# 192 channels as one strip of 128 and two half strips of 64, products between stencil quads, spreads issued from two queues

**Trace summary.** How to read it: one execution, slowest core, us unless ns; L and a number is a source line. 1 busy time by engine, 2 the same in 40 slices (tenths; PEclk the granted TensorE clock), 3 DMA queues, 4 the chain that set the end, 5 groups by cost and what they waited for, 6 DMA issues and landing times. The chain is left out here.

```text
span 9279.6 us, 144768 instructions
## 1 busy us (share of the span) xinstructions
PE 8037.3 (87%) x52902; PEld 4535.8 (49%) x52902; DVE 2987.8 (32%) x5097; ACT 2479.5 (27%) x4942; POOL 0.2 (0%) x4
## 2 busy tenths in 40 slices
PE   0499999999999999999999999998886598876787
PEld 0255555555555555555555555555222366554222
DVE  7422222222222222222222222222002676762444
ACT  0122222222222232222222223222222344442000
POOL 0000000000000000000000000000000000000000
PEclk9999999999999999999999999999887799997888
DMA  8688788878878878887887887886775344442999
GB/s 341 190 189 189 174 190 189 189 170 189 189 181 189 188 172 190 189 187 177 189 189 181 188 189 175 190 189 158 203 200 140 73 102 109 110 91 73 310 341 335
DMA packets 1243264, 1718.66 MB, mean 185 GB/s; under 512 B 189757, under 2 KB 1112942, under 8 KB 1191630
## 3 DMA queue, kind: packets, MB, share of 16 engines
q1 hardware_dynamic: 1224526, 1588.85, 71.2%
q10 hardware_dynamic: 18432, 125.84, 3.7%
HBM read 601.40 MB, written 293.86 MB: 96 GB/s over the span
## 5 line engine op out<-in xcount | busy, mean ns | idle before, releaser
L412 PE MATMUL ps_cv<-pa,mats 64*64 64x260 f32 x33792 | 2167.4, 386 | 249.0 <-DVE gq L586 177.7
L392 PE MATMUL ps_in<-xs,wcur 96*128 96x512 f32 x4096 | 1917.4, 619 | 27.3 <-DVE bcur L622 26.6
L412 PEld LDWEIGHTS ps_cv<-pa,mats 64*64 64x64 f32 x33792 | 1312.3, 134 | 1138.3 <-issue 892.0
L430 PE MATMUL ps_out<-gp,wout 128*96 128x256 f32 x8448 | 1825.9, 377 | 0.0
L430 PEld LDWEIGHTS ps_out<-gp,wout 128*96 128x96 f32 x8448 | 1365.8, 164 | 493.3 <-issue 66.0
L586 DVE TENSOR_TENSOR gq<-ps_cv,gq 128x260 f32<-128x260 f32 (+1 forms) x2176 | 802.7, 410 | 2278.2 <-PE ps_cv L412 2211.1
L499 ACT ACTIVATE gq<-ps_cv 128x260 f32<-128x260 f32 (+1 forms) x2176 | 703.2, 375 | 3060.2 <-PE ps_cv L412 3054.7
L392 PEld LDWEIGHTS ps_in<-xs,wcur 96*128 96x128 f32 x4096 | 751.3, 188 | 1070.4 <-issue 1070.4
L611 DVE TENSOR_TENSOR xr<-ps_out,xr 96x512 f32<-96x512 f32 x528 | 356.2, 676 | 2298.2 <-PE ps_out L430 2298.2
L477 ACT ACTIVATE ha<-ps_in,bcur 128x512 f32<-128x512 f32 x1024 | 703.5, 687 | 1093.9 <-PE ps_in L392 1093.9
L828 PE MATMUL ps_o<-oc,w 96*96 96x512 f32 x1024 | 539.2, 688 | 142.6 <-DMA oc<-cat_scratch 110.3
(11 more groups left out here) (132 smaller groups left out, 3357.1 us busy)
## 6 DMA issues: line engine op xcount, KB each, us to landing
pa<-ha SPq DMA_DIRECT2D x2048, 130.0 KB, 3.6
gp<-gq SPq DMA_DIRECT2D x2048, 130.0 KB, 3.9
pa<-ha SPq DMA_DIRECT2D x2048, 129.5 KB, 3.4
st_x<-x SPq DMA_DIRECT2D x32, 3072.0 KB, 9.9
xs<-x SPq DMA_DIRECT2D x128, 768.0 KB, 5.8
yin<-y_scratch SPq DMA_DIRECT2D x64, 1536.0 KB, 9.3
oy<-y_scratch SPq DMA_DIRECT2D x64, 1536.0 KB, 14.7
out<-oo ACTq DMA_DIRECT2D x64, 1536.0 KB, 14.0
```

Of the source, the lines that this page charges most:

```text
L392: mm = nc.tensor.matmul(ps_in[ry][:].rearrange("p (f r w) -> p f r w", f=2, w=PC), wcur[:, h, 2 * side + c, :], v, start=(h == 0), stop=(h ...
L412: mm = nc.tensor.matmul(ps_cv[side][i][Q * j:Q * j + Q, 0:n], mats[Q * i:Q * i + Q, dr, 8 * k + u, :], pa[Q * i:Q * i + Q, k, u, dr * W:dr ...
L430: mm = nc.tensor.matmul(ps_out[i % 2][:, lo * n:(lo + 1) * n].rearrange("p (r w) -> p r w", w=PC), wout[:, a, m * HALF:(m + 1) * HALF], v, ...
```

**Old kernel.**

| what | value |
|---|---|
| time, median of 3 runs | 9262.37 us (9261.06 to 9266.12) |
| profiled execution, its own time | 9282.25 us |
| its span in the trace | 9279.6 us |
| TensorE matmul busy | 8037.3 us, 87% of the span |
| TensorE weight load busy | 4535.8 us, 49% |
| VectorE busy | 2987.8 us, 32% |
| ScalarE busy | 2479.5 us, 27% |
| sync engine's queue, share of the 16 DMA engines' span | 71.2% |
| mean DMA rate | 185 GB/s |
| DMA share, 3000 to 3105 us | 0.88 at 190 GB/s |
| TensorE busy, granted clock, 3000 to 3105 us | 101.28 us, 1.00 |
| latest-ending chain | 5% of the span: loads of y in the last stage |

**Task.**

```
x = x + conv0(group_norm(x))        # x: 8 x 192 x 128 x 128
x = x + conv1(group_norm(x))

def conv0(x):                       # "layer 0"
    h = 1x1 product, 192 -> 510 channels
    h = per 2x2 patch and channel: irfft2(rfft2(patch) * fft_w)
    d = 3x3 depthwise convolution, 510 -> 1020 channels
    g = gelu(d[:510]) * d[510:]
    return 1x1 product, 510 -> 192 channels

def conv1(x):                       # "layer 1"
    x1 = 1x1 product, 192 -> 48 channels
    ... fractional and plain Fourier transforms of 32 of the 48 planes, small mixes ...
    return 1x1 product, 48 -> 192 channels
```

**Change tried.**

1. In `layer0` the channels lie as 128 partitions and, for the other 64 channels, as two half strips of pixels, one on partitions 0 to 63 and one on 64 to 127. A product is, for each of 2 pixel halves, one matmul with 128 contraction rows, then one with 64 rows from the strip's half. A projection has three parts: two with 128 output channels and one whose two pixel halves go to output partitions 0 to 63 and 64 to 127. Loads, residual loads and stores are three DMAs each instead of one.
2. The products of step t+1 stand one by one behind the four quads of conv(t) of half 0, the parts of project(t-1) behind the quads of half 1.
3. The sync engine's queue issues 4 of a spread's 8 DMAs, ScalarE's queue the other 4 (`spread_right`), in ScalarE's program order.
4. `layer1_in` puts the two pixel halves of a block on output partitions 0 to 47 and 64 to 111, in 2 instead of 4 activations per block. Its loads of y stay as they are; its stores are four per block instead of two.
5. The coefficient stages follow the new layout.

The new core of it:

```diff
@@ sync queue
-                        for dc in range(2):
-                            n = UNIT - 1 + dc
-                            for f in range(4):
-                                sp.dma_start(pa[4 * dc + f:P:8, k, :, SLOT - n:SLOT], ha[:, k, f, 0:n]).then_inc(pa_in[k], 16)
+                        for f in range(4):
+                            sp.dma_start(pa[f:P:8, k, :, W + 1:SLOT], ha[:, k, f, 0:UNIT - 1]).then_inc(pa_in[k], 16)
@@ TensorE
-                def product(b, t, q, c):
-                    pe.wait_ge(xs_in[q], b * (8 * T) + (t - q) * 8 + 16)
-                    for side in range(2):
-                        for ry in range(2):
-                            pe.wait_ge(hat_done, b * (8 * T) + (t * 8 + (4 * c + 2 * side + ry - 1)) + SEED)
-                            for h in range(2):
-                                v = xs[q][:, h, :].rearrange("c (r two w rx) -> c two rx r w", two=2, rx=2, w=PC)[:, ry]
-                                mm = nc.tensor.matmul(ps_in[ry][:].rearrange("p (f r w) -> p f r w", f=2, w=PC), wcur[:, h, 2 * side + c, :], v, start=(h == 0), stop=(h == 1))
-                            mm.then_inc(prod_done, 1)
+                def product(b, t, q, k):
+                    if k == 0:
+                        pe.wait_ge(xs_in[q], b * (24 * T) + (t - q) * 24 + 48)
+                    pe.wait_ge(hat_done, b * (4 * T) + (t * 4 + 2 * (k % 2) + k // 2) + SEED)
+                    out = [ps_in[h][:].rearrange("p (r rx w) -> p r rx w", rx=2, w=PC) for h in range(2)]
+                    for h in range(2):
+                        v = xs[q][:, h * HPIX:(h + 1) * HPIX].rearrange("c (r w rx) -> c r rx w", rx=2, w=PC)
+                        nc.tensor.matmul(out[h], wcur[:, 0, k, :], v, start=True, stop=False, skip_group_check=True)
+                    for h in range(2):
+                        v = xs[q][Q * h:Q * h + Q, PIX:XW].rearrange("c (r w rx) -> c r rx w", rx=2, w=PC)
+                        mm = nc.tensor.matmul(out[h], wcur[Q * h:Q * h + Q, 1, k, :], v, start=False, stop=True, skip_group_check=True)
+                    mm.then_inc(prod_done, 1)
...
+                def project(b, t, q, part, tail=False):
...
+                    rows = 1 if tail else 4
+                    n = rows * PC
+                    for lo in range(2):
+                        for a in range(4):
+                            for h in ((0,) if tail else (0, 1)) if part == 2 else (part,):
+                                v = gp[q][:, a].rearrange("p (qy qx) (r w) -> p qx r qy w", qy=2, w=W)[:, 1 - lo, 2 * h:2 * h + 2, :, lo:lo + PC]
...
+                                at = slice(Q * h, Q * h + Q) if part == 2 else slice(0, P)
+                                mm = nc.tensor.matmul(out[at, lo * n:(lo + 1) * n].rearrange("p (r qy w) -> p r qy w", qy=1 if tail else 2, w=PC),
+                                                      wout[:, a, P:P + Q] if part == 2 else wout[:, a, 0:P], v, start=(a == 0), stop=(a == 3), skip_group_check=True)
+                    mm.then_inc(out_done, 1)
...
-                        conv(b, t, 0)
...
-                        if more:
-                            product(b, t + 1, 1 - q, 0)
-                        if not static(t, 0):
-                            project(b, t - 1, 1 - q)
-                        conv(b, t, 1)
-                        if more:
-                            product(b, t + 1, 1 - q, 1)
+                        for quad in range(4):
+                            conv(b, t, 0, quad)
+                            if more:
+                                product(b, t + 1, 1 - q, (0, 2, 1, 3)[quad])
+                        for quad in range(4):
+                            conv(b, t, 1, quad)
+                            if quad < 3 and not static(t, 0):
+                                project(b, t - 1, 1 - q, quad)
@@ ScalarE
+                def spread_right(b, t, c):
+                    for side in range(2):
+                        k = 2 * side + c
+                        act.wait_ge(hat_done, b * (4 * T) + t * 4 + (2 * c + side + 1 + SEED))
+                        act.sem_inc(act_turn, 1)
+                        if not static(t, 0):
+                            act.wait_ge(edge_done[c], b * (T + 1) + t + (1 + SEED))
+                        for f in range(4):
+                            act.dma_start(pa[4 + f:P:8, k, :, W:SLOT], ha[:, k, f, :]).then_inc(pa_in[k], 16)
...
-                        for c in range(2):
-                            gelu(b, t, c)
-                            edge(b, t + 1, c)
-                            if not (last and static(t, T - 1)):
-                                evacuate(b, t + 1, c)
+                        for quad in range(4):
+                            gelu(b, t, 0, quad)
+                            if quad == 3:
+                                edge(b, t + 1, 0)
+                            if more:
+                                evacuate(b, t + 1, (0, 2, 1, 3)[quad])
+                        if more:
+                            spread_right(b, t + 1, 0)
+                        for quad in range(4):
+                            gelu(b, t, 1, quad)
+                        edge(b, t + 1, 1)
+                        if more:
+                            spread_right(b, t + 1, 1)
@@ layer1_in, TensorE
-                            for c in range(4):
-                                pe.wait_ge(z_done, b * (4 * per) + (i * 8 + 4 * q + c - 3) + SEED)
+                            for c in range(2):
+                                p = ps[2 * q + c]
+                                pe.wait_ge(z_done, b * (2 * per) + (i * 4 + 2 * q + c - 3) + SEED)
                                 for h in range(2):
-                                    mm = nc.tensor.matmul(ps[c][:], w1cur[:, h, :], yin[q][:, h, c * 512:(c + 1) * 512], start=(h == 0), stop=(h == 1))
+                                    for at, lo in ((0, 0), (HI, half)):
+                                        mm = nc.tensor.matmul(p[at:at + C1, :], w1cur[:, h, :], yin[q][:, h, lo + c * 512:lo + (c + 1) * 512],
+                                                              start=(h == 0), stop=(h == 1), skip_group_check=True)
                                 mm.then_inc(mm1, 1)
```

More of the change, by code:

```diff
@@ L128, in _, with norm_coefficients @@
                 nc.scalar.activation(std[:], var[:], ACT.Sqrt).then_inc(root, 1)
-def norm_coefficients(nc, name, agg, gavg, rstd, negmr, nb, eps):
+def norm_coefficients(nc, agg, same, rstd, negmr, nb, eps):
     with ExitStack() as ctx:
[L134 to L143, removed]
-        with nc.Block() as block:
+        dev = ctx.enter_context(nc.sbuf_tensor("norm1_dev", [P, 2, nb], F32))
+        sq = ctx.enter_context(nc.sbuf_tensor("norm1_sq", [P, 2, nb], F32))
+        var = ctx.enter_context(nc.sbuf_tensor("norm1_var", [HALF, 2, nb], F32))
+        std = ctx.enter_context(nc.sbuf_tensor("norm1_std", [HALF, 2, nb], F32))
+        gf = ctx.enter_context(nc.sbuf_tensor("norm1_gf", [P, 2, nb], F32))
+        gm = ctx.enter_context(nc.sbuf_tensor("norm1_gm", [HALF, 2, nb, 2], F32))
+        ps0 = [ctx.enter_context(nc.psum_tensor(f"norm1_ps0{j}", [P, 2 * nb], F32)) for j in range(2)]
+        ps1 = [ctx.enter_context(nc.psum_tensor(f"norm1_ps1{j}", [HALF, 2 * nb], F32)) for j in range(2)]
+        ps2 = [ctx.enter_context(nc.psum_tensor(f"norm1_ps2{j}", [HALF, nb], F32)) for j in range(2)]
+        v = ctx.enter_context(nc.semaphore("norm1_v"))
+        mm = ctx.enter_context(nc.semaphore("norm1_mm"))
+        root = ctx.enter_context(nc.semaphore("norm1_root"))
+        with nc.Block() as block:
+            @block.tensor
+            def _(pe):
+                for j in range(2):
+                    for i in range(2):
+                        ins = nc.tensor.matmul(ps0[j][:], same[:, i, j * P:(j + 1) * P], agg[:, i].rearrange("c b t -> c (b t)"), start=(i == 0), stop=(i == 1))
+                ins.then_inc(mm, 1)
+                for j in range(2):
+                    for i in range(2):
+                        ins = nc.tensor.matmul(ps1[j][:], same[:, i, 2 * P + j * HALF:2 * P + (j + 1) * HALF], agg[:, i].rearrange("c b t -> c (b t)"), start=(i == 0), stop=(i == 1))
+                ins.then_inc(mm, 1)
+                pe.wait_ge(v, 4)
+                for j in range(2):
+                    for i in range(2):
+                        ins = nc.tensor.matmul(ps2[j][:], same[:, i, 2 * P + j * HALF:2 * P + (j + 1) * HALF], sq[:, i], start=(i == 0), stop=(i == 1))
+                ins.then_inc(mm, 1)
@@ L186, in layer0 @@
     Q = P // 2
+    HPIX = PIX // 2
+    XW = PIX + HPIX
     with ExitStack() as ctx:
@@ L209, in layer0 @@
         zero = sb("zero", [P, 1])
-        xs = [sb(f"xs{p}", [HALF, 2, PIX]) for p in range(2)]
-        xr = [sb(f"xr{p}", [HALF, 2, PIX]) for p in range(2)]
+        xs = [sb(f"xs{p}", [P, XW]) for p in range(2)]
+        xr = [sb(f"xr{p}", [P, XW]) for p in range(2)]
         ha = sb("ha", [P, 4, 4, UNIT])
```

(174 more changed lines are left out.)

222 lines of the change are left out of this document (105 added, 117 removed).

**Estimate beforehand.** TensorE was taken to set the pace in layer0, and loads of y to become the limit in layer1_in. The sum was 9262 - 490 (layer0) - 110 (layer1_in) = 8660 us, range 8400 to 8980 us.

**Effect.** Run time went up by 8.8%.

The changed kernel took 10071.81 us (median of 4 runs, 10063.26 to 10101.52), the kernel before 9264.25 us beside it: ratio 1.0877, 95% interval 1.0855 to 1.0900. It is 8.8% slower.

A forecast was written before the change was run, and what follows sets the result against it.

The forecast's parts named there:

- Eight spread DMAs cost 10.43 / 2 = 5.2 us of issue: In layer0, ScalarE issues eight spread DMAs twice a step, between gelus the stencil waits for: 5.2 us of issue.
- about 1.5 us of new stall each time: In layer0, TensorE stalls about 1.5 us more at each of ScalarE's two issue blocks a step.
- 3.3 us a step: In layer0, the amount taken off the 7.1 us saving for the issue stall and the little room for transfers.
- What TensorE has to do meanwhile: In layer0, TensorE has roughly 5 us of other work while ScalarE issues its eight spread DMAs.
- Four matmul times into three: In layer0, paired half tiles run side by side: 3.6 us off products, 3.5 us off the projection, 7.1 us a step.
- The waits for the gate: In layer0, products between quads hide about 1 us a step of gate waits; ten more tile shape changes give it back.
- What arrives of that: In layer0, 3.8 us saved a step after the 3.3 us taken off, 128 x 3.8 = 490 us.
- The loop through the single buffer: In layer0, gather, spread, land through pa may outlast the step: 47.5 us a step, about 9300 us; slower had chance 0.06.
- 110 us off in `layer1_in`: In layer1_in, column pairs halve TensorE's work and the loads of y become the limit: 110 us off the stage.

The follow-up runs named there:

- 46 copies: Changed kernel with all DMAs issued by the sync engine and 46 ScalarE copies (a 6.8 us block) where ScalarE had issued its eight: 9578.76 us, ratio 1.0337.

**Why the prediction was wrong.**

The forecast was 8660 us, faster; the changed kernel took 10072 us. **The main cause is that ScalarE issues eight spread DMAs in one piece, twice a step, in front of a gelu for which the stencil waits.** A piece lasts 8.3 us, TensorE idles 4.9 us at each (1268.8 us in 258 waits), and its clock falls. With the sync engine issuing all DMAs and the rest of the change kept, the kernel took 8697 us; with copies of the same 8.3 us on ScalarE put where the DMAs had been, it took 10044 us again.

The step that failed: "Eight spread DMAs cost 10.43 / 2 = 5.2 us of issue", and from it "about 1.5 us of new stall each time". The place was seen, and 3.3 us a step were taken off for this stall and for the transfers; the measured loss against the kernel whose sync engine issues all is (10072 - 8697) / 128 = 10.7 us a step. The size was wrong in three ways, the first by far the largest.

- **The price of an issue.** The 0.65 us for one came from a trace in which one queue issued the spreads alone. With ScalarE's queue and the sync engine's issuing at the same time the median on ScalarE's was 0.99 us and the mean 1.04, so eight took 8.3 us and not 5.2. That accounts for 3.1 of the 3.4 us by which the stall of 4.9 us exceeds the forecast one. With 4.8 us of copies in that place the stall was 1.4 us and the kernel took 8722 us. A straight line from there to the 9579 us of a block of 6.8 us gives about 8900 us for 5.2 us, an estimate, and inside the range. The price of the issue was the one number on which the sign hung, and it was taken from a state that the change itself ends. The range of 8400 to 8980 us gave it no room to be 8.3 us.
- **What TensorE has to do meanwhile.** The prediction said roughly 5 us of other work, which by itself would leave 0.2 us of stall and not 1.5; it didn't say what the rest was for. Its 5.2 - 1.5 leaves 3.7 us covered. Blocks of 8.3, 6.8 and 4.8 us left 4.9, 3.8 and 1.4 us of waiting, so 3.0 to 3.4 us were covered: a small error.
- **The clock.** The sum had no term for it. For the same matmuls TensorE was busy for 7606.3 us in the changed kernel and 7213.0 us where the sync engine issued all: 393 us, with a granted clock of 0.89 in `layer0` against 0.96 (and 0.99 before the change). It sits at one of two levels, 1.2 and 2.4 GHz, and a quad that ran right behind a wait of 3.59 us took 3.75 us instead of 1.99. A wait of 1.34 us left the next quad at 1.99 us, and with 46 copies a quad behind a wait of 3.15 us took 3.40 us in one step and 1.99 us in others. The Trainium skill, "TensorE: Matmul & The Clock Gate", section "HAM oscillation — how this bites in real kernels", tells of a matmul loop that runs slow again behind its wait for a DMA, at every turn. The trace agrees for the wait of 3.59 us and not for the shorter one of 1.34 us.

969 us of idle time and 393 us of slower matmuls are the whole 1362 us between the spans of the changed kernel and of the one whose sync engine issues all.

The other terms:

- **Four matmul times into three**, in the products and in the projection, 7.1 us a step. The mechanism is right, the size a little too large. With the sync engine issuing all, a product lasted 3.10 us, from its start to that of the next quad, where three matmul times are 2.8 us; four of them save 2.4 us a step against twice 7.4 us, not 3.6. The three projection parts lasted 11.0 us together against 13.9, which saves 2.9 us, not 3.5. The Trainium skill, "TensorEngine Tiling (Array Packing)", section "Key Properties", says that a change of the tiling mode drains the engine; the 0.3 us extra of a product fits that, but no run here took the drain away.
- **The waits for the gate.** The forecast had the products between the quads hide 13.6 us in an image, about 1 us a step, and the changes of tile shape give it back. The 13.6 us belong to 523 us and not to an image; in the whole kernel it was 177.7 us, 1.4 us a step, and with the sync engine issuing all 11.7 us were left. Products and projection fall 1.8 us short of their forecast, so it was given back, a little more than forecast.
- **What arrives of that.** With the sync engine issuing all, the quickest steps took 39.4 us, 6.9 us less than the 46.29 before; 13 steps in the middle of an image took 41.3 us on average. Over a whole image, which also has its slower start and end, `layer0` went from 759.4 to 694.8 us, 4.0 us a step. The forecast had 3.8 us with ScalarE issuing. That the two are close, and 8697 close to 8660 us, is luck: the forecast number held a stall that this run doesn't have.
- **The loop through the single buffer** of `pa`, the input of the stencil, named as the strongest way to a slower kernel (9300 us), was not the way. TensorE waited 0.8 us for `pa` in the changed kernel and 218.6 us where the sync engine issues all, 1.7 us a step. The DMA share in `layer0` fell from 0.82 to 0.65 in the changed kernel.
- **110 us off in `layer1_in`:** 118 us measured (613.1 to 494.8 us), and by the way that was forecast: inside the stage TensorE's busy share fell from 85% to 68%, and the DMA share rose from 0.74 to 0.92, at 250 GB/s where it was 203.

The change without ScalarE's issues is worth 6.1%. With ScalarE's issues kept but put in fours behind two gelus the kernel took 8597 us, 7.3% under the kernel before.

**What to carry to other kernels.**

An engine that computes pays for each DMA that it issues, in its own program order. Before moving issues to it, find who waits for its next result, and how long that engine can go on without it; put no longer piece there at once. Here blocks of 4.8 us cost 25 us in all, which is no more than the noise, 6.8 us cost 882 and 8.3 us cost 1347, with the same work moved. TensorE could go on for 3.0 to 3.4 us of a block; the wait of 1.4 us at each of the shortest blocks was nearly made up for, by 132 us less waiting for `pa` and 53 us less busy time among others, and the longer ones also took the matmul clock along. An issue time read where one queue works alone doesn't hold for two; price it also at twice that and see whether the sign of the sum survives.

**What the runs showed of the hardware.**

When two queues issue at the same time, one issue takes longer on each. In the changed kernel ScalarE's queue took 0.99 us for a DMA of a spread (median) and the sync engine's 0.95 us for one of a gather, which fell into the same time; with the sync engine issuing all they were 0.60 and 0.69 us. In a stretch of 7.5 us where both issued, each queue put out one DMA in about 1 us, so both together one in about 0.5 us. It isn't a fixed price: with half of each spread moved to ScalarE in the kernel before, where both queues issued spreads at once, the medians were 0.77 and 0.72 us, and 16 DMAs went out in 7.2 us, one in 0.45 us. What the two share, the traces don't show. The Trainium skill, "DMA: Bandwidth & Descriptors", section "Issuing engines are not separate DMA queues", says that DMAs from several engines run on the same 16 DMA engines and that issuing from more of them only saves the time on the sequencer, "which is usually small relative to the DMA itself". No run here shows which DMA engine moved what; that 206 GB/s moved in `layer0` with the issues in portions on both queues, and 202 with the sync engine's alone (1500 to 5800 us), fits the first part. The issue isn't small here: 0.99 us stand beside 4.5 us from issue to landing, and are spent on an engine that others wait for.
